# Half of the slice weights turned in the gathering, attention features as sums of products

### What does this kernel compute?

```python
# slice attention (H = 8 heads, G = 64 slices, a Hydra mixer between)
sw = softmax((xm @ W_slice.T + b_slice) / temp, axis=-1)     # 4096 tokens x 512 weights
st = einsum('bhnc,bhng->bhgc', fx, sw) / (snorm + 1e-05)     # gather
ot = _hydra(st, ...)                                         # mixer, 64 slices long
out = einsum('bhgc,bhng->bhnc', ot, sw)                      # scatter back, with the same weights
x = x + out @ out_w.T + out_b
# graph attention, its first lines
feat_1 = x @ a[:Fdim]          # one number for a token (as a row here, and as a column)
feat_2 = x @ a[Fdim:]
e = leaky_relu(feat_1 + feat_2.T, 0.2)
att = where(adj > 0, e, NEG_INF); U = softmax(att, axis=1); prop_u = U @ x
```

### What was edited?

In the gathering, TensorE also turns the first tile of each pair, ScalarE copies it from PSUM, and the queue stores it turned; only the second tile of each pair is stored unturned. The mixer loads and turns those 16 tiles (a ring of four slots of one tile in place of three of two), one of them behind its last step. In the scatter stage the tokens are no longer turned. VectorE multiplies the normed tokens by the two halves of `a` and sums along the features; ScalarE scales the identity by each token's first feature, and TensorE multiplies the diagonals by a matrix of ones to get the rows. The second half of `r_rows` is raised and exponentiated in the first attention stage. All VectorE chains share one semaphore.

```diff
 # slice_gather, ScalarE
+            def keep_turned(u, b):
+                act.wait_ge(gathered_pair, u + 5)
+                act.wait_ge(swT_stored[b], 8 * u + 16 - 8 * b)
+                nc.scalar.activation(swT[:, b, :], turn_ps[:, :], ACT.Copy).then_inc(swT_ready, 1)
...
                 if inside or k < pairs:
                     exponentials(k, m % 2)
+                if inside or k >= 2:
+                    keep_turned(k - 2, m % 2)
 # slice_gather, TensorE, gather(u, m)
-                        ins = nc.tensor.matmul(gath[:, g, :], sw[:, m % 2, at:at + P], xn[:, m, q, :], start=False, stop=False)
+                        nc.tensor.matmul(gath[:, g, :], sw[:, m % 2, at:at + P], xn[:, m, q, :], start=False, stop=False)
+                pe.wait_ge(swT_ready, u + 1)
+                for g in range(4):
+                    ins = nc.tensor.transpose(turn_ps[:, g * P:(g + 1) * P], sw[:, m % 2, g * P:(g + 1) * P], core.ident[:, :])
                 ins.then_inc(gathered_pair, 1)
 # slice_gather, SyncE
-                    sp.dma_start(core.sw_dram[bass.ds(u, 1), :, :].rearrange("a p f -> p (a f)"), sw[:, b, :]).then_inc(sw_stored[b], 16)
+                    sp.dma_start(core.sw_dram[bass.ds(u, 1), :, :].rearrange("a p f -> p (a f)"), sw[:, b, HG:2 * HG]).then_inc(sw_stored[b], 16)
+                    sp.wait_ge(swT_ready, u + 2)
+                    sp.dma_start(core.swT_dram[bass.ds(2 * u, 1), :, :].rearrange("a p f -> p (a f)"), swT[:, b, :]).then_inc(swT_stored[b], 16)
 # mixer
-SW_RING = 3
+SW_RING = 4
-TURNS = (2, 2, 2, 1, 2, 2, 2, 1, 1, 17)
+TURNS = (2, 2, 2, 1, 2, 2, 2, 1, 1, 1)
 # scatter_and_factors, ScalarE
-            def copy_turned(g):
-                act.wait_ge(turned, g + 1)
+            def diagonals(g):
+                act.wait_ge(feats_ready, g + 1)
                 if g >= 2:
                     act.wait_ge(rows_done, g - 1)
-                nc.scalar.activation(xnT[:, g % 2, :], xnT_ps[:, g % 2, :], ACT.Copy).then_inc(xnT_ready, 1)
+                for q in range(4):
+                    t = 4 * g + q
+                    ins = nc.scalar.activation(diag[:, g % 2, q * P:(q + 1) * P], core.ident[:, :], ACT.Copy, scale=feats[:, 0, t:t + 1])
+                ins.then_inc(diag_ready, 1)
...
+                if 1 <= k <= NB:
+                    diagonals(k - 1)
                 if k >= 2:
-                    copy_turned(k - 2)
-                if k >= 3:
-                    copy_rows(k - 3)
-            copy_rows(NB - 1)
+                    copy_rows(k - 2)
 # scatter_and_factors, VectorE
+            def products(g):
...
+                for k in range(2):
+                    ins = nc.vector.tensor_tensor(prod[:, k, :, :], core.x[:, tiles, :], bcast_row(a_rows[:, k, :], 4), ALU.mult)
+                own(ins)
+                nc.vector.tensor_reduce(feats[:, :, tiles], prod[:, :, :, :], AX.X, ALU.add).then_inc(feats_ready, 1)
 # scatter_and_factors, TensorE
             def products(g):
-                pe.wait_ge(xnT_ready, g + 1)
+                pe.wait_ge(diag_ready, g + 1)
                 if g >= 2:
                     pe.wait_ge(rows_copied, g - 1)
-                for q in range(4):
-                    t = 4 * g + q
-                    nc.tensor.matmul(feats_ps[:, 2 * t:2 * t + 2], xnT[:, g % 2, q * P:(q + 1) * P], a_cols[:, :], start=True, stop=True)
-                nc.tensor.matmul(rows_ps[:, g % 2, :], a_wide[:, :], xnT[:, g % 2, :], start=True, stop=True).then_inc(rows_done, 1)
+                nc.tensor.matmul(rows_ps[:, g % 2, :], ones[:, :], diag[:, g % 2, :], start=True, stop=True).then_inc(rows_done, 1)
...
             for k in range(NB + 2):
-                if k >= 2:
-                    turn(k - 2)
                 if k < NB:
                     scatter(k)
 # propagate_first: ScalarE ahead of unit RING, VectorE ahead of the first unit
+                    nc.scalar.activation(second_rows, second_rows, ACT.Exp, scale=SLOPE - 1.0).then_inc(rows_exped, 1)
+            nc.vector.tensor_scalar(second_rows, second_rows, core.top_all[:, :], 0.0, ALU.add, ALU.max).then_inc(rows_raised, 1)
```

More of the change, by code:

```diff
@@ L77, in __init__, with own @@
     def __init__(self, nc, args, out):
-        self.nc, self.args, self.out = nc, args, out
+        self.nc, self.args, self.out, self.chain = nc, args, out, None
     def stage(self, name):
         return Stage(self, name)
+    def own(self, dve):
+        self.chain = self.chain or Chain(dve, self.ctx.enter_context(self.nc.semaphore("dve_own")))
+        return self.chain
 class Stage:
@@ L347, in _ @@
         def _(dve):
-            own = Chain(dve, dve_own)
+            own = core.own(dve)
             def read_strip(s):
@@ L532, in slice_gather @@
     gath = st.ps("gath", [P, 4, F])
+    turn_ps = st.ps("turn_ps", [P, HG])
+    swT = st.sb("swT", [P, 2, HG])
     rooted = st.sem("rooted")
@@ L541, in slice_gather @@
     gathered_pair = st.sem("gathered_pair")
+    swT_ready = st.sem("swT_ready")
     sw_stored = [st.sem(f"sw_stored{k}") for k in range(2)]
+    swT_stored = [st.sem(f"swT_stored{k}") for k in range(2)]
     gath_done = st.sem("gath_done")
     x_stored = st.sem("x_stored")
-    dve_own = st.sem("dve_own")
     pairs = NT // 2
@@ L570, in _ @@
                 sp.sem_inc(sw_stored[b], 16)
+                sp.sem_inc(swT_stored[b], 16)
             sp.dma_start(natural(core.x_dram), core.x[:, :, :]).then_inc(x_stored, 16)
@@ L694, in _ @@
             pe.sem_inc(exped, 2)
+            pe.sem_inc(swT_ready, 1)
             banks = gath[:, :, :].rearrange("p g f -> p (g f)")
@@ L836, in load @@
                 if i >= SW_RING:
-                    sp.wait_ge(turned, 2 * (i - SW_RING) + 2)
+                    sp.wait_ge(turned, i - SW_RING + 1)
                 sp.dma_start(slots[i % SW_RING], core.sw_dram[PAIR_ORDER[i]]).then_inc(sw_in[i % SW_RING], 16)
             load(2)
+            load(3)
+            sp.dma_start(core.coef[:, :], a["L1_gnn_temp"].partition_broadcast(P)).then_inc(core.coef_in, 16)
             for i in range(PAIRS):
@@ L958, in keep_turned @@
                 for n in range(done, done + tiles):
-                    i = n // 2
-                    if n % 2 == 0 and i >= SW_RING:
-                        act.wait_ge(swT_stored[i % SW_RING], 16 * (i // SW_RING))
+                    if n >= SW_RING:
+                        act.wait_ge(swT_stored[n % SW_RING], 16 * (n // SW_RING))
                     act.wait_ge(turned, n + 1)
-                    nc.scalar.activation(swT[:, i % SW_RING, n % 2, :], turn_ps[:, n % 2, :], ACT.Copy).then_inc(swT_ready, 1)
+                    nc.scalar.activation(swT[:, n % SW_RING, :], turn_ps[:, n % 2, :], ACT.Copy).then_inc(swT_ready, 1)
                 done += tiles
@@ L995, in turn @@
                 for n in range(done, done + tiles):
-                    i = n // 2
-                    if n % 2 == 0 and i >= 2:
-                        pe.wait_ge(sw_in[i % SW_RING], 16 * (i // SW_RING + (1 if i % SW_RING == 2 else 0)))
                     if n >= 2:
+                        pe.wait_ge(sw_in[n % SW_RING], 16 * (n // SW_RING + (n % SW_RING >= 2)))
                         pe.wait_ge(swT_ready, n - 1)
                     for k in range(4):
-                        at = n % 2 * HG + k * P
-                        last = tr(turn_ps[:, n % 2, k * P:(k + 1) * P], slots[i % SW_RING][:, at:at + P], core.ident[:, :])
+                        last = tr(turn_ps[:, n % 2, k * P:(k + 1) * P], slots[n % SW_RING][:, k * P:(k + 1) * P], core.ident[:, :])
                     last.then_inc(turned, 1)
@@ L1082, in slice_attention @@
         core.sw = st.sb("sw", [P, 2, 2 * HG])
+        core.coef_in = core.late.sem("coef_in")
         core.x_back = [core.late.sem(f"x_back{k}") for k in range(4)]
@@ L1101, in scatter_and_factors @@
     rstd = st.sb("rstd", [P, NT])
-    a_cols = st.sb("a_cols", [F, 2])
-    a_wide = st.sb("a_wide", [F, P])
-    xnT = st.sb("xnT", [P, 2, BANK])
+    a_rows = st.sb("a_rows", [P, 2, F])
+    ones = st.sb("ones", [P, P])
+    prod = st.sb("prod", [P, 2, 4, F])
+    diag = st.sb("diag", [P, 2, BANK])
     feats = st.sb("feats", [P, 2, NT])
     top = st.sb("top", [P, 1])
-    top_all = st.sb("top_all", [P, 1])
+    top_all = core.top_all
     expo = st.sb("expo", [P, 3, NT])
@@ L1124, in scatter_and_factors @@
     normed = st.sem("normed")
-    turned = st.sem("turned")
-    xnT_ready = st.sem("xnT_ready")
+    feats_ready = st.sem("feats_ready")
+    diag_ready = st.sem("diag_ready")
     rows_done = st.sem("rows_done")
     rows_copied = st.sem("rows_copied")
-    feats_done = st.sem("feats_done")
     top_ready = st.sem("top_ready")
@@ L1144, in _ @@
                 for c in range(2):
[L1145 to L1148, removed]
+                    sp.dma_start(swT[:, g % 2, c, :, :, :].rearrange("p q k n -> p q (k n)"),
+                                 core.swT_dram[4 * g + 2 * c:4 * g + 2 * c + 2].rearrange("q p n -> p q n")).then_inc(swT_in[g % 2], 16)
```

(51 more changed lines are left out.)

34 lines of the change are left out of this document (13 added, 21 removed).

### What did one profiled run look like?

One profiled execution on the slowest core, in us unless ns is written; L12 is line 12 of the kernel. 1 busy time (PEld: TensorE's weight loads), 2 busy tenths in 40 slices (PEclk: granted clock), 3 DMA queues, 4 the chain that ended last, 5 costly groups with the idle time before them and its releaser, 6 DMA issues. The chain is left out here.

```text
span 1257.8 us, 12611 instructions
## 1 busy us (share of the span) xinstructions
PE 1041.3 (83%) x4089; PEld 518.6 (41%) x4089; DVE 766.0 (61%) x1199; ACT 591.1 (47%) x1057; POOL 40.9 (3%) x55
## 2 busy tenths in 40 slices
PE   1887899995787656759999999944999999849997
PEld 1333334443456546634444344421333333315564
DVE  4333444435896413249888898866888888763332
ACT  3444332204884320145555555524777777515564
POOL 0000000000100200000000000000000020020000
PEclk9999999997999868859999999976999999958999
DMA  8999999972524973200000000002030497035785
GB/s 295 419 421 419 419 417 421 407 258 76 180 117 168 337 279 137 75 9 1 1 1 1 1 1 1 1 0 76 8 145 8 173 160 127 3 133 210 285 314 197
DMA packets 68943, 210.60 MB, mean 167 GB/s; under 512 B 6901, under 2 KB 21141, under 8 KB 60438
## 3 DMA queue, kind: packets, MB, share of 16 engines
q1 hardware_dynamic: 62598, 194.14, 40.6%
q0 software_dynamic: 6288, 15.73, 5.7%
HBM read 144.84 MB, written 23.07 MB: 134 GB/s over the span
## 5 line engine op out<-in xcount | busy, mean ns | idle before, releaser
L422 PE MATMUL gcn_acc<-gcnp_cols,gcnp_y 128*128 128x512 f32 x512 | 230.2, 607 | 42.8 <-DMA gcnp_cols<-in_adjT 41.7
L1627 PE MATMUL att_acc<-att2p_z,keep_x 128*128 128x512 f32 x512 | 223.2, 598 | 28.7 <-DVE att2p_z L1605 28.6
L1422 PE MATMUL att_psum<-att1p_z,keep_x 128*128 128x512 f32 x512 | 230.7, 603 | 16.1 <-DVE att1p_z L1387 16.1
L1376 ACT ACTIVATE att1p_z<-attn_r_rows,attn_token 128x2048 f32<-128x2048 f32 x64 | 133.9, 2095 | 123.0 <-PE att_psum L1422 120.9
L1587 ACT ACTIVATE att2p_above<-attn_r_rows,attn_token 128x1024 f32<-128x1024 f32 x128 | 158.6, 1241 | 69.8 <-DVE att2p_z L1605 64.9
L1605 DVE SCALAR_TENSOR_TENSOR att2p_z<-att2p_above,attn_token,masked_mask 128x1024 f32<-128x1024 f32 x128 | 164.6, 1287 | 38.0 <-PE att_acc L1627 37.9
L422 PEld LDWEIGHTS gcn_acc<-gcnp_cols,gcnp_y 128*128 128x128 f32 x512 | 97.4, 194 | 175.0 <-issue 170.6
L1387 DVE SCALAR_TENSOR_TENSOR att1p_z<-att1p_z,attn_token,masked_mask 128x2048 f32<-128x2048 f32 x64 | 150.3, 2348 | 18.1 <-ACT att1p_z L1376 18.0
L1627 PEld LDWEIGHTS att_acc<-att2p_z,keep_x 128*128 128x128 f32 x512 | 88.3, 191 | 163.1 <-DVE att2p_z L1605 99.6
L1422 PEld LDWEIGHTS att_psum<-att1p_z,keep_x 128*128 128x128 f32 x512 | 95.3, 191 | 138.6 <-issue 120.6
L340 ACT ACTIVATE gcnp_rows<-gcnp_rows 128x1344 f32<-128x1344 f32 (+7 forms) x56 | 75.8, 1353 | 145.2 <-DMA gcnp_rows<-in_adj 145.1
(11 more groups left out here) (304 smaller groups left out, 949.4 us busy)
## 6 DMA issues: line engine op xcount, KB each, us to landing
gcnp_cols<-in_adjT SPq DMA_DIRECT2D x64, 1024.0 KB, 10.6
mlp_picked<-masked_mask SPq DMA_DIRECT2D x64, 512.0 KB, 3.8
sw_scratch<-slice_sw SPq DMA_DIRECT2D x16, 512.0 KB, 2.6
swT_scratch<-mix_swT SPq DMA_DIRECT2D x16, 512.0 KB, 6.1
scat_swT<-swT_scratch SPq DMA_DIRECT2D x16, 512.0 KB, 4.5
masked_mask<-in_L_ffn_WrT SPq DMA_DIRECT2D x2, 4096.0 KB, 12.1
masked_mask<-masked_mask POOLq DMA_DIRECT2D x2, 4096.0 KB, 38.2
gcnp_rows<-in_adj SPq DMA_DIRECT2D x12, 672.0 KB, 8.6
```

Of the source, the lines that this page charges most:

```text
L422: last = nc.tensor.matmul(acc[:, c, :], y[:, t % 2, :], cols[:, 2 * (t % 2) + k // 4, (c % 4) * BANK:(c % 4 + 1) * BANK], start=t == 0, st ...
L1376: nc.scalar.activation(z[:, n % RING, :], core.r_rows[:, half * HALF:(half + 1) * HALF], ACT.Relu, scale=core.token[:, j, LOW:LOW + 1], bi ...
L1422: last = nc.tensor.matmul(core.psum[:, ACC_BANKS[half][k], :], core.x[:, j, :], z[:, n % RING, k * BANK:(k + 1) * BANK], start=j == 0, sto ...
L1627: last = nc.tensor.matmul(acc[:, 2 * c + k, :], core.x[:, j, :], z[:, c % 2, k * BANK:(k + 1) * BANK], start=j == 0, stop=j == NT - 1)
```

### How long did it take before?

| what | value |
|---|---|
| median of three executions | 1259.96 us |
| the profiled execution | 1259.58 us, its span 1257.8 us |
| TensorE busy | 1041.3 us (83%) |
| VectorE busy | 766.0 us (61%) |
| ScalarE busy | 591.1 us (47%) |
| weight gathering, last copy to its scratch issued | about 390 us |
| first copy of a turned tile in the mixer's part of the timeline read | 395.56 us |
| last copy of a turned tile | 451.33 us |
| first layer norm root of the scatter stage | 467.59 us |
| first exponential of the attention | 557.95 us |

### Faster or slower?

Run time went down by 3.2%.

The kernel after takes 1219.17 us (median of 4 runs, 1217.79 to 1223.24); the kernel before took 1260.37 us beside it (4 runs, 1259.01 to 1262.96). The ratio is 0.9676, 95% interval 0.9647 to 0.9705: 41 us faster. The profiled execution has a span of 1218.6 us against 1257.8 us, 39.2 us less.

| stretch | before, us | after, us | difference |
|---|---|---|---|
| start to the mixer's first product | 393.96 | 397.17 | +3.2 |
| to the end of the last copy of a turned tile | 57.97 | 36.60 | -21.4 |
| to the first layer norm root of the scatter stage | 15.66 | 22.49 | +6.8 |
| to the first exponential of the attention | 90.36 | 58.80 | -31.6 |
| first attention stage | 304.61 | 305.24 | +0.6 |

What follows compares the result with a forecast made beforehand. Three stages run one after another, so each loss or gain reaches the end; VectorE sets the gathering's pace. Gathering +6, mixer -21, scatter stage with moved row work -31 sum to -46 us: 1214 us, between 1204 and 1225.

Steps and rivals of the forecast that it cites:

- the mixer's tail: End of mixer: after its chain only turning, copying and storing remain; with one tile left there, 22 us go.
- the scatter stage: Scatter stage: a group takes 6.5 us, perhaps 7, not 10.60; with the shorter drain some 30 us saved.
- the gathering's loss: Gathering: four more turns slightly exceed TensorE's idle time; pair about 4.95 us, 4 us lost, 2 us more at the end.
- the crowding behind the mixer: End of mixer: 1 us taken off the saving for loads that now crowd at the chain's end.
- the row work that moved: Half the row work moves into the attention, costing ScalarE and VectorE little there; 1 us gained.
- The strongest way to end slower: Gathering: turned tile's copy ties TensorE and ScalarE into a ring, step 8.2 us, kernel 1266 us; slower has chance 0.02.

### Why was the prediction right?

I forecast 1214 us (1204 to 1225) and a gain of 46 us; it became 1219.2 us, 41 us less than before. The two large terms held: the mixer's tail and the scatter stage. Of the small ones the gathering's loss was put too high, the crowding behind the mixer far too low, and a loss in the second attention stage had no term. These misses partly cancel, so the total came out closer than its small terms.

**The main cause: the scatter stage, -31.6 us (forecast -31 with the row work that moved).** From its first layer norm root to the attention's first exponential it took 90.4 us and takes 58.8 us. Before, TensorE stood idle 2.92 us in every group of four tiles, because ScalarE copied the turned tokens behind the newest group's root, and that root had to wait for TensorE's newest products and VectorE's statistics. Merely placing that copy ahead of the root in the old kernel, all work kept, shortened the stage to 71.7 us and the kernel from 1261.2 to 1242.2 us: 18.7 of the 31.6 us are the order of the work, with the higher clock that came with it. Of them 11.6 us lie in the groups. A group there takes 8.4 us and not 10.6; 1.4 of the 2.2 us is the shorter wait (1.56 us and not 2.92), the rest lies in products that run at a higher granted clock. The other 7.1 us lie behind the last root: 2.7 us because the products of one more group now run ahead of it, and 4.4 us because TensorE's last products ran at a granted clock of 1.00 (2.4 GHz) and not 0.53 (near the lower level, 1.2 GHz), a row product in 1.10 us and not 2.05 us. The prediction had put no figure on the clock. The other 12.9 us came only with the new features: no turns and no feature columns on TensorE, 2.5 us of VectorE work in their place. With them a group takes 5.96 us and VectorE, idle 7.4 us of 10.6 before, is busy nearly without a break, except in groups whose scatter products run 5.36 us in place of 3.73; those take 7.8 us. I had said 6.0 us for VectorE and 6.5 to 7 us for a group. How the 12.9 us divide between less TensorE work and the 1.56 us wait that the reordered old kernel still had was not tried. All these lengths are of one profiled execution each: the new stage took 57.7 to 62.1 us in three kernels with the same code for it, the old one 90.4 to 92.0 us in three, so the split is good to some 3 us, and the finding is not in doubt.

**The mixer's tail, forecast -22 us: -21.4 us.** The last copy of a turned tile ended 58.0 us behind the mixer's first product and ends 36.6 us behind it. The gathering and the mixer changed alone, with the old scatter stage, gave 1247.9 us beside 1261.2; the scatter stage changed alone gave 1234.7. Multiplied, the two ratios (0.9866 and 0.9801) give 0.967, that of the whole (0.9676).

**The step that was mis-sized most: "I take off 1 us for loads that now crowd at the chain's end".** It is 6.8 us. The tail had hidden the reload of 2 MB of x: before, it landed while tiles were still being turned. Now the last stores of turned tiles share the DMA engines with it, and the stage cannot end before these stores land: the next stage's first load is issued 6.8 us behind the last copy, not 3.0. With the reload cut to an eighth that became 2.5 us and the first root came 3.7 us sooner. This is shown. The Trainium skill, page "DMA: Bandwidth & Descriptors", section "Queues, rings and completion order", says that each DMA engine takes turns between its queues, a packet at a time. That the queues share the engines agrees with the trace: the last five stores of 256 KB, on one queue, took 7.1 us (median) to land while the reload ran on another, and 2.6 us with the reload cut. The other 2.8 us lie between the first load and the first product (7.4 us, not 4.6). Neither the new layout of the scratch alone (5.1 us) nor the second group's loads straight behind the first alone (4.7 us) makes them. They come in the kernels that have both, and why stays open.

**The gathering, forecast +6 us: +3.2 us.** I took four more turns of a tile to cost TensorE 0.88 us, from 0.44 us for two, and so the pair to grow by 0.25 us. TensorE's idle time shrank by only 0.42 us: two turns in a row show 0.44 us and four show 0.60 us, so a further turn adds 0.08 us and not half of 0.44 us. The idle time was enough, and the pair stayed at 4.7 us. Only the end, with its last turn, copy and store, became longer, by 3 us where I had 2.

**The row work moved into the attention, forecast to cost little there and given no term: +0.6 us** in the first attention stage (304.6 to 305.2 us), less than that stage varies between executions.

**The second attention stage, of which I had said nothing: +4.9 us** (228.8 to 233.7). The change keeps the maximum in a tile of one float per partition, allocated ahead of the attention's large tiles, and those moved. The 2 MB that are reloaded at that stage's start then land in 10.4 us in place of 8.6, VectorE and so TensorE wait longer, and TensorE's granted clock over the first 20 us is 0.62 in place of 0.79. An unused tile of one float in the old kernel gives 10.1 us and a stage of 231.8 us; the new kernel with the maximum in a free column of another tile gives 8.6 us and 228.9 us. So some 3 to 5 us of the gain were lost to where a tile lies. The Trainium skill, page "DMA: Bandwidth & Descriptors", section "How a descriptor splits into AXI transactions", says that a transaction has to start on a 256-byte boundary, so that a descriptor which starts elsewhere also fetches the bytes from the boundary below it; it says this of reads, and what the small tile moved is where the load writes. Something of the kind would fit rows of 512 bytes which keep their number of packets (1472) and take the engines' time from 50.8% to 61.4% of the window. The tiles' addresses are not in the trace and no other shift than one float was tried, so it is an explanation and not shown. That the tile makes the slow load is shown; how it does is open.

The strongest way to end slower, a ring between TensorE and ScalarE in the gathering with a pair of 8.2 us, did not come: the pair takes 4.71 us, and the copy of a turned tile finds its place behind the exponentials.

### What carries over to other kernels?

In a stage that runs group by group, look first at what an engine waits for in the middle of a group: if it is a step of an older group that stands in some queue behind a step of the newest one, try swapping the two before removing work. Here it is a two-line change worth 19 us, more than the 12.9 us of the stage that the new way to the features added. When a tail is cut, list the transfers that it hid: they now end the stage. And look where small long-lived tiles lie: one float per partition ahead of a large tile cost the 2 MB load into it 1.5 to 1.8 us, and a free column of another tile avoided that. Placing it behind the large tile was not tried.

### What did the runs show of the hardware that I had not expected?

- A 2 MB load from DRAM to SBUF in 512-byte rows took 8.5 to 8.6 us to land in three kernels and 10.0 to 10.4 us in five, and the five are those with a tile of one float per partition allocated ahead of its destination.
- Four TensorE turns of 128x128 in one go showed 0.60 us, two showed 0.44 us: 0.08 us for each further one, where I had reckoned with 0.22 us.
- Five 256 KB stores took 7.1 us (median) to land while a 2 MB load ran on another queue, and 2.6 us with that load cut to an eighth.
- The same 32 scatter products took 3.73 us or 5.36 us in neighbouring groups. The granted clock over the stage was 0.77 before and 0.85 after, and 0.80 in another kernel with the code of after for this stage, where three steps of seven were slow and not one. What decides which groups run slow was not found.
